# Routing and slot scatter of a mixture-of-experts layer moved into the loop of the attention before it

## The diff under test

Within the attention's loop each batch's rows of x1 are now normalised (two steps after the batch's scores) and stored; for each pair of batches they are turned, multiplied with the router, routed (`choose`), ranked and numbered (`place`, `number`), in small operations spread over the seven tiles of a step. Since the final counts are not known in the loop, slots are given out in pages of one expert tile, and a page belongs to the expert that first needed it. The scatter of a batch is issued from GpSimd in the loop, seven steps after the batch's scores. The pipeline drains over seven steps instead of one. The zeros are written by eight DMAs from ScalarE's queue ahead of the loop. The probabilities are multiplied with the inverse of their sum on ScalarE instead of VectorE. The expert network's front then loads the turned rows and splits them into high and low parts, finds each tile's expert from the page ends, and runs the shared expert.

```diff
-def attention_pipeline(eng, nb, step):
+class Links:
+    def __init__(self, eng, sem, pair, per, done):
+        self.eng, self.sem, self.pair, self.per, self.n = eng, sem, pair, per, done
+    def after(self, passed=None):
+        self.eng.wait_ge(self.sem, self.pair.pair(self.per, self.n))
+        if passed is not None:
+            self.eng.sem_inc(passed, 1)
+    def done(self, instruction):
+        self.n += 1
+        instruction.then_inc(self.sem, 1)
+def attention_pipeline(eng, nb, step, last):
     def known(n):
-        step(n % 2, *(Batch(0, n + k) if 0 <= n + k < nb else None for k in (0, -1, 1, 2, 3)))
-    for n in range(-3, 2):
+        step(n % 2, lambda k: Batch(0, n + k) if 0 <= n + k < nb else None)
+    for n in range(-3, 10):
         known(n)
-    with eng.Fori(0, (nb - 6) // 2) as i:
-        for off in (2, 3):
-            step(off % 2, *(Batch(i, off + k) for k in (0, -1, 1, 2, 3)))
-    for n in range(nb - 4, nb + 1):
+    with eng.Fori(0, (nb - 4 - 10) // 2) as i:
+        for off in (10, 11):
+            step(off % 2, lambda k: Batch(i, off + k))
+    for n in range(nb - 4, nb + last):
         known(n)
...
+                    if odd and near(-5) is not None:
+                        pair = near(-5)
+                        wait_apart(sp, zT_done, pair.pair(1, 1), sp_passed)
+                        sp.dma_start(zT_rows[:, :, bass.ds(pair.count(Q), Q2)], zT[:, :, :]).then_inc(zT_stored, 16)
+                    if odd and v is not None:
+                        wait_apart(sp, route, v.pair(LINKS, LINKS), sp_passed)
+                        sp.dma_start(page_ends[bass.ds(v.pair(1), 1), :], ends[0:1, :]).then_inc(pages_stored, 16)
+                        with nc.allow_non_contiguous_dma(reason="eight numbers to a row"):
+                            for dst, src in ((slots_out, slot), (weights_out, slot_weight)):
+                                sp.dma_start(dst[at(v, 2), :, :].rearrange("a q k -> q a k"), src[:, :, :]).then_inc(slots_stored, 16)
+                    if w is not None:
+                        p = w.parity
+                        if not w.first(2):
+                            wait_apart(sp, sent[p], w.uses() * TOP, sp_passed)
+                        wait_apart(sp, z_stored[p], w.uses(1), sp_passed)
+                        sp.dma_start(z_now[p][:, :], z_rows[at(w), :, :].rearrange("a q d -> q (a d)")).then_inc(z_back[p], 16)
+                    if u is not None:
+                        wait_apart(sp, z_done, u.count(1, 1), sp_passed)
+                        sp.dma_start(z_rows[at(u), :, :].rearrange("a q d -> q (a d)"), z[:, u.parity, :]).then_inc(z_stored[u.parity], 16)
                     if s is not None:
-                        share = zeroed.shape[0] // NB
-                        sp.dma_start(zeroed.rearrange("(b k p) d -> b p k d", b=NB, p=128)[at(s), :, :, :].rearrange("a p k d -> p (a k) d"),
-                                     zeros[:, :].unsqueeze(1).broadcast_to([128, share // 128, D])).then_inc(zeros_out, 16)
                         if not s.first(2):
-                            sp.wait_ge(stored[s.parity], s.uses())
+                            wait_apart(sp, stored[s.parity], s.uses(), sp_passed)
                         sp.dma_start(x_res[s.parity][:, :], x[at(s), :, :].rearrange("a q d -> q (a d)")
                                      ).then_inc(res_in[s.parity], 16)
-                    if odd and e is not None:
-                        load_latents(e, e.first(1))
-
-                sp.wait_ge(zeros_ready, 1)
-                attention_pipeline(sp, NB, step)
-                sp.wait_ge(zeros_out, 16 * NB)
+
+                attention_pipeline(sp, NB, step, TAIL)
...
+                def scatter(v, start, stop):
+                    p = v.parity
+                    if start == 0:
+                        if v.first(1):
+                            pool.wait_ge(zeros_out, 16 * ZERO_PARTS)
+                        wait_apart(pool, route, v.pair(LINKS, LINKS), pool_passed)
+                        wait_apart(pool, z_back[p], v.uses(1), pool_passed)
+                    for k in range(start, stop):
+                        nc.gpsimd.indirect_dma_start(out=zeroed, out_offset=bass.IndirectOffsetOnAxis(ap=slot[:, p, k:k + 1], axis=0),
+                                                     in_=z_now[p][:, :], in_offset=None).then_inc(sent[p], 16)
+
...
+                def step(odd, near):
+                    t, f, g, e, u, v = (near(k) for k in (-1, 1, 2, 3, -2, -7))
+                    if f is not None:
+                        media(f)
+                    if v is not None:
+                        scatter(v, 0, 4)
+                    if u is not None:
+                        row_rstd(u)
                     if t is not None:
                         pool.wait_ge(res_in[t.parity], t.uses(1))
                         nc.gpsimd.tensor_tensor(x_res[t.parity][:, :], x_res[t.parity][:, :], gbo[:, :], ADD).then_inc(xb_done, 1)
...
+                def norm_probs(b, r):
+                    n = tile_no(b, r)
+                    act.wait_ge(rinv_done, b.count(R, r + 1))
+                    nc.scalar.activation(probs[n][:, :], probs[n][:, :], ACT.Copy, scale=rinv[:, n:n + 1]).then_inc(probs_done, 1)
+
+                def step(odd, near):
+                    s, t, f, g, u = (near(k) for k in (0, -1, 1, 2, -2))
+                    turned, chooses = (None, near(-5)) if odd else (near(-4), None)
+                    if chooses is not None:
+                        act.wait_ge(logits_mm, chooses.pair(1, 1))
+                        if not chooses.first(2):
+                            act.wait_ge(route, chooses.pair(LINKS, SPLIT - LINKS))
+                        nc.scalar.activation(score[:, :, :], logit_ps, ACT.Exp, scale=-1.0).then_inc(odds_done, 1)
                     for r in range(R):
+                        if r == 0 and t is not None:
+                            norm_probs(t, R - 1)
+                        if r >= 1 and s is not None:
+                            norm_probs(s, r - 1)
                         if s is not None:
                             exps(s, r)
...
+                        if r == 5 and turned is not None:
+                            act.wait_ge(zT_mm, turned.pair(1, 1))
+                            if not turned.first(2):
+                                act.wait_ge(logits_mm, turned.pair(1))
+                                act.wait_ge(zT_stored, turned.pair(16))
+                            nc.scalar.activation(zT[:, :, :], zT_ps, ACT.Copy).then_inc(zT_done, 1)
+                        if r == 6 and u is not None:
+                            act.wait_ge(f_shift_done, u.count(1, 1))
+                            if not u.first(2):
+                                act.wait_ge(zT_mm, u.pair(1))
+                                act.wait_ge(z_stored[u.parity], u.uses())
+                            nc.scalar.activation(z[:, u.parity, :], x_res[u.parity][:, :], ACT.Identity, bias=f_shift[:, 0:1],
+                                                 scale=f_rstd[:, 0:1]).then_inc(z_done, 1)
...
+                act.wait_ge(zeros_ready, 1)
+                share = zeroed.shape[0] // ZERO_PARTS
+                for part in range(ZERO_PARTS):
+                    act.dma_start(zeroed[part * share:(part + 1) * share, :].rearrange("(k p) d -> p k d", p=128),
+                                  zeros[:, :].unsqueeze(1).broadcast_to([128, share // 128, D])).then_inc(zeros_out, 16)
+                attention_pipeline(act, NB, step, TAIL)
...
-                def norm_probs(b, r):
+                def inverse(b, r):
                     n = tile_no(b, r)
                     dve.wait_ge(exp_done, b.count(R, r + 1))
                     nc.vector.reciprocal(rinv[:, n:n + 1], rowsum[:, n:n + 1]).then_inc(rinv_done, 1)
-                    dve.wait_ge(rinv_done, b.count(R, r + 1))
-                    nc.vector.tensor_scalar(probs[n][:, :], probs[n][:, :], rinv[:, n:n + 1], None, MUL).then_inc(probs_done, 1)
...
+                def row_stats(u):
+                    dve.wait_ge(out_done, u.count(1, 1))
+                    V.bn_stats(f_stats[:, :], x_res[u.parity][:, :]).then_inc(f_raw, 1)
+                    if not u.first(1):
+                        wait_apart(dve, f_shift_done, u.count(1), dve_passed)
+                    wait_apart(dve, f_raw, u.count(1, 1), dve_passed)
+                    V.bn_aggr(f_mv[:, :], f_stats[:, :]).then_inc(f_bn, 1)
+
+                def row_shift(u):
+                    dve.wait_ge(f_rstd_done, u.count(1, 1))
+                    if not u.first(1):
+                        dve.wait_ge(z_done, u.count(1))
+                    V.scalar_tensor_tensor(out=f_shift[:, :], in0=f_mv[:, 0:1], scalar=-1.0, in1=f_rstd[:, :], op0=MUL, op1=MUL
+                                           ).then_inc(f_shift_done, 1)
+
+                def choose(pair, r, links):
+
+                    if r == 0:
```

(159 more changed lines are left out.)

445 lines of the change are left out of this document (230 added, 215 removed).

## What the kernel has to compute

```python
x = x + jnp.tanh(g_xattn[0]) * _L0_xattn_ref(ctx_1024, _layernorm(x, axis=-1), ...)
x = x + jnp.tanh(g_ffn[0]) * _L0_ffn_ref(_layernorm(x, axis=-1), ...)
...
def _route(xf, router_w, e_bias):
    scores = jax.nn.sigmoid(xf @ router_w.T)
    sb = scores + e_bias
    grp = jax.lax.top_k(sb.reshape(S, G, epg), K // TG)[0].sum(-1)
    gidx = jax.lax.top_k(grp, TG)[1]
    ...
    topk_idx = jax.lax.top_k(masked, K)[1]
    w = jnp.take_along_axis(scores, topk_idx, axis=1)
    w = w / (w.sum(-1, keepdims=True) + 1e-20)
...
shared = jax.nn.silu(xf @ sh_gate_w) * (xf @ sh_up_w) @ sh_down_w
order = jnp.argsort(fe, stable=True)      # rows sorted by expert
sorted_x = xf[order // K]
g, u = ragged_dot(sorted_x, gate_w, group_sizes), ragged_dot(sorted_x, up_w, group_sizes)
o = ragged_dot(silu(g) * u, down_w, group_sizes) * weight
```

## The kernel as it stood

| What | us |
|---|---|
| time, median of 3 runs (3000.8 to 3003.53) | 3003.01 |
| the profiled execution's own time | 2998.6 |
| its span in the profile | 2996.9 |
| busy PE (TensorE) | 2436.3 |
| busy DVE (VectorE) | 1812.2 |
| busy POOL (GpSimd) | 1433.2 |
| busy ACT (ScalarE) | 1156.4 |

### One profiled run, no edit

The page is one execution under the profiler, slowest core; times in us unless marked ns, Lnnn a source line. Parts: engine busy times, 40 slices in busy tenths (PEclk is TensorE's granted clock), DMA queues, the critical chain, the costliest instruction groups (busy, mean ns, idle before and its releaser), DMA issues. The chain is left out here.

```text
span 2996.9 us, 51610 instructions
## 1 busy us (share of the span) xinstructions
PE 2436.3 (81%) x15726; PEld 2188.4 (73%) x15726; DVE 1812.2 (60%) x4175; ACT 1156.4 (39%) x2459; POOL 1433.2 (48%) x1351
## 2 busy tenths in 40 slices
PE   4799999999999999609600699999967888849999
PEld 4699999999998989508500588888866766628887
DVE  3677777777777776586830355555546666555555
ACT  2344444444444444203100466666642222223332
POOL 0323322332232222107877788888867777513333
PEclk8899999999999999859855799999988778769999
DMA  2211111112111120103225799999974444320001
GB/s 78 81 62 58 58 58 61 58 61 75 62 58 59 63 75 26 54 1 130 97 100 164 230 301 297 298 299 299 296 223 128 126 127 131 98 67 17 11 10 50
DMA packets 263759, 340.53 MB, mean 114 GB/s; under 512 B 41740, under 2 KB 214632, under 8 KB 263688
## 3 DMA queue, kind: packets, MB, share of 16 engines
q1 hardware_dynamic: 230850, 272.81, 29.2%
q0 software_dynamic: 23040, 58.75, 6.4%
q10 hardware_dynamic: 9798, 8.08, 0.9%
HBM read 199.22 MB, written 136.55 MB: 112 GB/s over the span
## 5 line engine op out<-in xcount | busy, mean ns | idle before, releaser
L1759 POOL TENSOR_TENSOR r_w_lo<-r_w_raw,r_w_hi 128x768 fp32r<-128x768 f32 x176 | 325.0, 1847 | 103.6 <-ACT r_w_hi L1778 102.4
L477 ACT ACTIVATE probs<-score_ps,nmax 128x487 f32<-128x487 f32 x224 | 149.7, 668 | 513.0 <-DVE nmax L582 513.0
L1796 DVE TENSOR_TENSOR r_xT_lo<-r_turn_ps,r_xT_hi 128x512 fp32r<-128x512 f32 x176 | 121.8, 692 | 323.5 <-ACT r_xT_hi L1773 323.5
L2118 POOL DMA_INDIRECT slots_in<-g_z_now,g_slot_now x224 | 241.7, 1079 | 157.7 <-DMA g_slot_now<-g_slot 89.7
L1426 POOL DMA_INDIRECT c_got<-slots_out,c_slot x256 | 251.6, 983 | 77.0 <-issue 68.1
L1818 PE MATMUL r_turn_ps<-g_ident,r_rows 128*128 128x128 f32 x704 | 107.1, 275 | 197.7 <-DMA r_rows<-slots_in 197.7
L1778 ACT ACTIVATE r_w_hi<-r_w_raw 128x768 fp32r<-128x768 f32 x176 | 148.6, 845 | 294.8 <-DMA r_w_raw<-in_L_ffn_packed 294.4
L1818 PEld LDWEIGHTS r_turn_ps<-g_ident,r_rows 128*128 128x128 f32 x704 | 82.0, 142 | 198.6 <-DMA r_rows<-slots_in 198.5
L74 PE MATMUL r_up_ps<-r_xT_hi,r_w_hi 128*128 128x256 f32 x704 | 200.6, 285 | 1.1 <-POOL r_w_lo L1759 1.1
L76 PE MATMUL r_up_ps<-r_xT_hi,r_w_lo 128*128 128x256 f32 x704 | 200.4, 285 | 0.0
L75 PE MATMUL r_up_ps<-r_xT_lo,r_w_hi 128*128 128x256 f32 x704 | 200.3, 285 | 0.0
(11 more groups left out here) (349 smaller groups left out, 8226.5 us busy)
## 6 DMA issues: line engine op xcount, KB each, us to landing
r_w_raw<-in_L_ffn_packed SPq DMA_DIRECT2D x176, 384.0 KB, 4.1
slots_in<-zeros SPq DMA_DIRECT2D x32, 1408.0 KB, 9.5
r_rows<-slots_in SPq DMA_DIRECT2D x176, 256.0 KB, 4.3
slots_out<-r_y SPq DMA_DIRECT2D x176, 256.0 KB, 4.3
ctx_raw<-in_ctx SPq DMA_DIRECT2D x32, 375.0 KB
c_cT<-in_ctx_T SPq DMA_DIRECT2D x32, 368.0 KB, 3.3
c_got<-slots_out,c_slot POOLq DMA_INDIRECT x256, 2.7
L_w_raw<-in_L_ffn_packed SPq DMA_DIRECT2D x10, 384.0 KB, 3.1
```

The costliest lines, as they stand in the source:

```text
L477: nc.scalar.activation(probs[n][:, :], score_ps[:, n, 0:KEYS], ACT.Exp, bias=nmax[:, n:n + 1], accum_out=rowsum[:, n:n + 1]).then_inc(exp_ ...
L1759: nc.gpsimd.tensor_tensor(lo[:, :], buf(w_raw, d)[:, :], hi[:, :].bitcast(F32), SUB).then_inc(w_done, 1)
L1796: nc.vector.tensor_tensor(lo[:, :], turn_ps[:, a.off % 2, :], hi[:, :].bitcast(F32), SUB).then_inc(x_done, 1)
L2118: nc.gpsimd.indirect_dma_start(out=xs, out_offset=bass.IndirectOffsetOnAxis(ap=slot_now[n][:, k:k + 1], axis=0), in_=z_now[n][:, :], in_of ...
```

## Timing with the edit

The edit cost 3.0% of the run time.

The time rose from 3003.27 to 3090.85 us (medians of four runs each); the ratio is 1.0301, 95% interval 1.0262 to 1.0339. The kernel became slower by about 88 us.

What follows compares the result with a forecast made beforehand. The prediction took TensorE to bound the attention loop, before and after the change. Its terms, 3003 - 265 + 80 + 45 + 40 = 2903, were taken as 2890 us since the last two may overlap with other waits; range 2805 to 2965.

Steps and rivals of the forecast that it cites:

- the loop's term: Attention loop: VectorE's longer in-order queue now and then holds up a turn, 2.5 us a batch, 80 us in all.
- The gain behind the loop: Stretch from about 1,220 to 1,640 us: 420 us shrink to an estimated 155, removing 265 us.
- 45 us of drain: End of the attention pipeline: the drain grows by six steps with the last pair's operations in them, 45 us.
- Loading and splitting: Behind the loop: loading and splitting turned rows and reading the pages, 40 us, beside 115 for the shared expert.
- the last pair's chain: In the drain: the last pair's chain of operations lies in the six added steps, 45 us together.
- VectorE's load: Attention loop: VectorE loses 10.4 us per pair, gains about 20, so goes from 50 to about 61 of 70 us.
- The start: Front of ScalarE's queue: first x1 stores stand behind the zero fill, and the next residual loads wait on them, 40 us.
- The rival that was named: Attention loop: VectorE becomes the limit, half a microsecond per small link, 10 us more a batch, about 3140 us; slower 0.06.

## Review

### Why the prediction was wrong

The forecast was 2890 us, faster; the kernel took 3090.85 us against 3003.27, slower by 3%. The step that failed is the loop's term, 2.5 us on a batch.

**The main cause.** About 75 small routing operations per pair of batches were put into VectorE's one ordered queue, between operations that each score tile waits for; the attention's loop grew by 202 us over 31 steps, and this ate the whole gain of 201 us behind it. Shown by taking parts away: a tile of its own for ScalarE's Exp, so that it need not wait for VectorE's 16 weight operations, shortened the 31 steps by 62 us. With that, and the zeros moved, leaving out the choice of experts shortened them by another 90, and leaving out ranking and numbering too by another 24; then a pair of steps took 71.7 us, against 70.4 before the change and 86.2 after it. The wait they work through shows it too: from 600 to 1100 us TensorE waited for normalised probabilities 7.5 us before the change and 33.1 after it; with the tile apart and the zeros moved 35.3, without the choice 8.3, without the ranking and numbering too 3.6. What stood beside it: ScalarE issued eight DMAs of 5.6 MB at the top of the loop and stood at them for 108 us, and the first batch ended 85 us late. With the zeros issued in 32 pieces from SyncE alone, the first batch ended at 161 us instead of 250, and the kernel took 3022.18 us.

**The gain behind the loop: right.** Forecast: 265 us off and 45 us of drain on, 220 net. Measured: 201, of which 197 lie before the routed experts begin: that stretch fell from 442 to 245 us, 75 of them drain, so 272 off. Loading and splitting took 31 us where 40 were assumed, the shared expert 123 where 115 were. The drain was mis-sized, by 30 us, and for another reason than the last pair's chain that the forecast named: some 50 scatters are still to be issued from GpSimd when the last batch ends, at 1.25 us each, with three waits of about 3 us between pairs and 4.5 us to the first load behind them. With all routing but about ten operations of a pair left out, the drain still took 73.1 us, against 75.4.

**VectorE's load: right in sum, in part by luck. What it does to the loop: wrong, and this is the step that failed.** The forecast put VectorE at about 61 us busy in a pair (its own terms give 60), and it is 61.8. But some 5 of these are time by which routing operations take longer in the loop than in the drain, two of them 2.3 us each; nothing in the sum stood for that. From the load it concluded that TensorE stays the limit; it named the right mechanism, that VectorE's longer queue will hold up a turn, but put 2.5 us on a batch for it without working it out, 80 us in all; it was 6.5 us, 202 us in all, about 62 of them from the pause below. A sum of busy time says whether the work fits in, not whether it is done in time. The inverse of a tile's sums is 0.15 us of work, but in an odd step it can sit behind 4.2 us of routing: in one tile the sums were there at 553.7 us and the inverse came at 559.6, ScalarE waited 4.5 us, TensorE 1.2. TensorE has, by the code, two score tiles to run ahead with, so such a delay comes out in the step; and VectorE then waits for the engines that it made late, so it can be idle a quarter of the odd step and still set its length. With the tile apart and the zeros moved VectorE was busy 75.4% of the odd step, and 74.6% when the choice was left out as well; TensorE was busy 89% and 97%. Also, even and odd steps were treated as one: before the change an odd step already had 27 us of VectorE's work in its 37.8 us, and the choice went into the odd step, so there it became 35.7. That removing the operations brings the time back is shown; that it is their place in the queue and not their amount is argued from the waits, since no run kept all of them and put a tile's inverse ahead of them.

**The pause of TensorE was not in the sum at all.** The router's logits were put into a bank that the odd step's first products need, and ScalarE's Exp, which empties it, waited for VectorE. In one odd step TensorE stood 3.5 us there and then ran at a granted clock of 0.50 for 5 us, so the wait was paid twice. Without it the 31 steps took 62 us less.

**The start: mechanism wrong, size half.** 40 us were put on stores that would stand behind the zeros in the queue. It was the issuing engine itself that stood, for 108 us, so that its copies of the loop started late, and the first batch ended 85 us late. The forecast reckoned with 9.5 us from issue to landing of a 1.4 MB piece and put nothing on the issue: before the change, one piece to a step, an issue took 0.41 us; the median of the eight was 14.8.

**The rival that was named came closest.** VectorE as the limit, 10 us more a batch, 3140 us. The chance given to slower, 6%, was far too small. Its reason was wrong, though: it wanted half a microsecond for each small operation, a link of the chain, and in the drain most take 0.2 to 0.3 us, one directly behind the other. What cost time in the loop was what stood behind them.

**The normalisation on ScalarE was worth its hop.** With it back on VectorE the kernel took 3212.38 us, 122 us more.

### What to carry to other kernels

Work that is moved into a software pipeline costs what it delays, not what it sums to: look at what stands behind it in the same engine's queue, step by step (odd and even apart), and how far the engine that sets the pace can run ahead. An engine can be a quarter idle and still set the time, as VectorE was here; adding a known amount of work to it, or taking some away, and watching the step's length tells this where busy shares do not. Issue long DMAs from an engine that has nothing urgent behind them, and ask which operation has to empty a borrowed bank, and what that one waits for. A lag of several steps in a pipeline leaves as many batches of the lagging engine's work for the drain.

### What the runs showed of the hardware

An issuing engine can stand at a DMA: eight of 5.6 MB from ScalarE took 0.4 us for the first issue and 14 to 19 us for most others, 108 us for the last seven. From SyncE the pieces of 1.4 MB, six in a row, had a median issue of 3.5 us. 5632 KB in 14.84 us are 389 GB/s, and from 80 to 165 us, while ScalarE stood, the DMA engines moved 387 GB/s: from the second on the issue went at the pace of the transfers. The Trainium skill, in "DMA: Bandwidth & Descriptors", section "Issuing engines are not separate DMA queues", calls the time to initiate a DMA "usually small relative to the DMA itself"; here the medians are 14.8 us for the issue and 35.2 us to landing, so in this case it is not small, and the measurement decides.

VectorE's operation at `L823` takes 0.292 us in the drain, and 2.606 us in the loop. In the loop it meets two operations of GpSimd, one directly behind the other (0.73 and 1.84 us, the low parts of latents and context): in the tile shown GpSimd's first began at 554.84, VectorE's at 554.92, GpSimd's second at 555.54, and the two engines ended nearly together, at 557.38 (GpSimd) and 557.52 us. In even steps `L897` fares the same: 0.224 us in the drain, 2.551 us from 600 to 1100 us. The group of `L823` in the lines view for 600 to 1100 us, and for the drain:

```profile
L823 DVE SCALAR_TENSOR_TENSOR e_work<-e_count,e_biased 112x128 f32<-112x128 f32 x6 | 15.6, 2606 | 0.2
```

```profile
L823 DVE SCALAR_TENSOR_TENSOR e_work<-e_count,e_biased 112x128 f32<-112x128 f32 x2 | 0.6, 292 | 0.1
```

The Trainium skill, in "SBUF — State Buffer", section "SBUF: two separate sides", says that a VectorE operation with two inputs in SBUF and a GpSimd operation that reads SBUF lock the same ports for a whole instruction, and that "the other fully blocks"; these rows agree: VectorE's operation, which began second, takes 2.3 us longer, until GpSimd's two are done. No run here took that meeting away by itself (leaving out the choice of experts took `L823` out with it), so what it is worth in the time stays open.
